# Softmax bias bands on VectorE out of PSUM, all low halves on GpSimd, and a new order of the attention pairs

## What was changed

The band multiply moves to VectorE and reads PSUM: ScalarE writes the exponential of a tile in two pieces, the part outside the band into `probs`, and the band back into its own PSUM bank, from where VectorE multiplies it by the bias into `probs`. The constant bias is now kept on one side of each tile only, so the bands are 218 or 346 columns wide. All low halves go to GpSimd, except for two in the last head. The scores rotate over three banks instead of two and wait for the band, not for the exponential. Projection 0 of pairs 3 to 7 (the columns `WQ`) is computed first by its high product alone, from which ScalarE casts the high part; then minus the high part (by a product with minus the identity) and all three products are summed, and ScalarE casts that rest to the low part, in place of VectorE's subtraction. Each pair's turned context is kept, and the output products of pairs 0 to 4 all run in pair 6.

```diff
+NEAR = 2 * FAR + P - 2
+EDGE = P - FAR + 1
+BAND = NEAR + 2 * EDGE
-FAR_ROWS = 4 * TPB
+FAR_ROWS = 2 * TPB
-POOL_LO = ((2, 3), (2, 3))
-POOL_LO_BUT_LAST, POOL_LO_LAST = ((), ()), ((), (1,))
-ACT_PARTS = ((0, 0), (0, 1))
+POOL_LO_LAST = (0, 2)
+ACT_PARTS = ((0, 0), (0, 1)) + tuple((n, 0) for n in range(3, PAIRS))
 def band_of(kt):
     first = P * kt - FAR + 1
-    q0, q1 = max(0, first), min(S, first + BAND)
-    return q0, q1, q0 - first
+    q0, q1 = (0 if kt < 2 else first), (first + NEAR if kt < 2 else S)
+    return q0, q1, q0 - first + EDGE
+def outer_of(kt):
+    q0, q1, _ = band_of(kt)
+    return (q1, S) if kt < 2 else (0, q0)
...
-        def st_bank(kt):
-            return bank[kt % 2]
+        def st_bank(n, hh, kt):
+            return bank[(8 * n + 4 * hh + kt) % 3]
+        ROUGH = twin[2]
...
# ScalarE
+            def exponential(n, hh, kt):
+                act.wait_ge(scores_done, 8 * n + 4 * hh + kt + 1)
+                if kt == 0 and n > 0:
+                    act.wait_ge(pv_done, 2 * n - 1 + hh)
+                o, (q0, q1) = (hh * TPB + kt) * S, outer_of(kt)
+                act.activation(probs[:, o + q0:o + q1], st_bank(n, hh, kt)[:, q0:q1], ACT.Exp)
+                q0, q1, _ = band_of(kt)
+                act.activation(st_bank(n, hh, kt)[:, q0:q1], st_bank(n, hh, kt)[:, q0:q1], ACT.Exp).then_inc(exp_done, 1)
...
+                pair_hi_part(it + 2, 0)
+                exponential(it, 0, 0)
+                lo_part(it + 2, 0)
...
# VectorE
             def band(n, hh, kt):
...
-                dve.tensor_tensor(probs[:, o + q0:o + q1], probs[:, o + q0:o + q1],
-                                  exp_bias[:, g2 - c0:g2 - c0 - (q1 - q0):-1], ALU.mult).then_inc(band_dve, 1)
+                dve.tensor_tensor(probs[:, o + q0:o + q1], st_bank(n, hh, kt)[:, q0:q1],
+                                  exp_bias[:, g2 - c0:g2 - c0 - (q1 - q0):-1], ALU.mult).then_inc(band_done, 1)
...
+            for it in range(1, LAST - 1):
+                tops(it + 1, 1)
+                reciprocals(it - 1, 0)
+                band(it, 0, 0)
+                normalise(it - 1, 0)
+                tops(it + 1, 2)
+                band(it, 0, 1)
+                band(it, 0, 2)
+                tops(it + 1, 3)
+                reciprocals(it - 1, 1)
+                band(it, 0, 3)
+                normalise(it - 1, 1)
+                pair_lo_part(it + 2, 1)
+                band(it, 1, 0)
+                tops(it + 2, 0)
+                band(it, 1, 1)
+                v_lo_part(it + 2)
+                band(it, 1, 2)
+                band(it, 1, 3)
...
# TensorE
             def scores(n, hh, kt):
                 idx = 8 * n + 4 * hh + kt
-                if idx >= 2:
-                    pe.wait_ge(exp_done, idx - 1)
+                if idx >= 3:
+                    pe.wait_ge(band_done, idx - 2)
...
+            for it in range(1, LAST - 1):
+                project_hi(it + 2, 0)
                 scores(it, 0, 0)
                 scores(it, 0, 1)
+                project_rest(it + 2, 0)
+                rough_scores(it + 1, 2)
                 scores(it, 0, 2)
                 scores(it, 0, 3)
+                project(it + 2, 1)
+                rough_scores(it + 1, 3)
+                attend(it - 1, 1)
                 scores(it, 1, 0)
+                turn_tops(it + 1)
+                rough_scores(it + 2, 0)
                 scores(it, 1, 1)
+                turn_context(it - 1)
                 scores(it, 1, 2)
+                project(it + 2, 2)
                 scores(it, 1, 3)
                 attend(it, 0)
+                rough_scores(it + 2, 1)
+            out_product(0)
+            scores(LAST - 1, 0, 0)
+            scores(LAST - 1, 0, 1)
+            out_product(1)
...
```

More of the change, by code:

```diff
@@ L65 @@
 WARM_HEAD = (11, 3, 2, 2, 4, 3)
-POOL_LO = ((2, 3), (2, 3))
-POOL_LO_BUT_LAST, POOL_LO_LAST = ((), ()), ((), (1,))
-ACT_PARTS = ((0, 0), (0, 1))
+POOL_LO_LAST = (0, 2)
+ACT_PARTS = ((0, 0), (0, 1)) + tuple((n, 0) for n in range(3, PAIRS))
 POOL_PARTS = ((1, 1),)
-DVE_BAND_LAST = (2, 3)
 FFN_ORDER = (2, 5, 0, 3, 1, 4)
 def pool_lo_tiles(n, hh):
-    return {PAIRS - 2: POOL_LO_BUT_LAST, PAIRS - 1: POOL_LO_LAST}.get(n, POOL_LO)[hh]
+    return POOL_LO_LAST if (n, hh) == (PAIRS - 1, 1) else tuple(range(TPB))
 def dve_lo_tiles(n, hh):
     return [kt for kt in range(TPB) if kt not in pool_lo_tiles(n, hh)]
[L90 to L95, removed]
 def lo_count(tiles, n, hh):
@@ L128, in shape_constants @@
     for j in range(TPB):
[L129 to L138, removed]
+        first, end = outer_of(j)
+        for part in range(2):
+            r = 2 * j + part
+            keyrows[1 + r, P * j:P * j + P] = 1
+            for h in range(H):
+                p = h * FAR_ROWS + r
+                select[bucket_of(FAR if j < 2 else -FAR), p] = 1
+                masks[p, part] = 1
+                masks[p, 2 + h] = 1
+                indicator[p] = (q >= first) & (q < end)
     return {"fixed": np.concatenate([np.eye(P, dtype=np.float32), masks], axis=1),
@@ L204, in adaln_program @@
         far_of = sb("far_of", [P, H])
-        far = sb("far", [P, 3 * 2])
-        far_hi = sb("far_hi", [P, 2], F16)
+        far = sb("far", [P, 3])
+        far_hi = sb("far_hi", [P, 1], F16)
         cT = sb("cT", [P, 3])
@@ L267, in adaln_program @@
         block = ctx.enter_context(nc.Block())
-        def st_bank(kt):
-            return bank[kt % 2]
[L272 to L283, removed]
+        def st_bank(n, hh, kt):
+            return bank[(8 * n + 4 * hh + kt) % 3]
+        TURN, PV, PROJ = bank[3], bank[6], bank[7]
+        FIRST_BANKS = bank[2:6]
+        ROUGH = twin[2]
         def pv_bank(n, hh):
-            return PROJ if n >= PAIRS - 2 and hh == 0 else PV
-        CTX_BANKS = (TURN, PROJ)
-        RESID_BANKS = (bank[3], bank[2])
+            return bank[1] if (n, hh) == (LAST, 1) else PV
+        WOUT, SPREAD_BANK = PROJ, bank[5]
+        CTX_BANKS = (bank[2], bank[0])
+        RESID_BANKS = (bank[4], bank[5])
         GATE_BANK, MOE_BANK = WOUT, PV
-        UP_BANKS = (bank[0], bank[1], TURN)
-        MOE_BACK = (PROJ, TURN)
-        LN_BANKS = ((bank[0], bank[1]), (PROJ, TURN))
+        UP_BANKS = (bank[0], bank[1], bank[2])
+        MOE_BACK = (TURN, bank[2])
+        LN_BANKS = ((bank[0], bank[1]), (TURN, bank[2]))
         LEFT, RIGHT = HALVES = slice(0, S // 2), slice(S // 2, S)
@@ L514, in far_constants @@
             def far_constants():
-                both, lo, rows = far[:, 0:2], far[:, 2:4], far[:, 4:6]
+                both, lo, rows = far[:, 0:1], far[:, 1:2], far[:, 2:3]
                 pool.wait_ge(far_step, 2)
@@ L550, in _, with lo @@
             lo_part(1, 1)
[L552 to L568, removed]
+            def lo(n, hh, kt):
+                o = (hh * TPB + kt) * S
+                pool.wait_ge(band_done, 8 * n + 4 * hh + kt + 1)
+                pool.tensor_tensor(probs_lo[:, o:o + S], probs[:, o:o + S],
+                                   probs[:, o:o + S].bitcast(BF16)[:, 1:2 * S:2],
+                                   ALU.subtract).then_inc(lo_pool, 1)
             def ffn_weights_lo(k):
@@ L593, in expert_constants @@
                 pool.tensor_scalar(b2g[:, :], gates[:, 1:2], b2_sum[:, 1:2], None, ALU.mult).then_inc(ffn_ready, 1)
-            for it in range(PAIRS):
+            lo(0, 0, 0)
+            lo(0, 0, 1)
+            lo(0, 0, 2)
+            lo(0, 0, 3)
+            lo(0, 1, 0)
+            pair_weights_lo(3)
+            lo(0, 1, 1)
+            lo(0, 1, 2)
+            lo(0, 1, 3)
+            for it in range(1, LAST - 1):
+                lo(it, 0, 0)
+                lo(it, 0, 1)
+                lo(it, 0, 2)
+                lo(it, 0, 3)
+                lo(it, 1, 0)
+                lo(it, 1, 1)
+                if it + 3 < PAIRS:
+                    pair_weights_lo(it + 3)
                 if it == 4:
                     gate_difference()
[L598 to L603, removed]
+                lo(it, 1, 2)
+                lo(it, 1, 3)
+            lo(LAST - 1, 0, 0)
+            lo(LAST - 1, 0, 1)
+            lo(LAST - 1, 0, 2)
+            lo(LAST - 1, 0, 3)
+            lo(LAST - 1, 1, 0)
+            lo(LAST - 1, 1, 1)
+            lo(LAST - 1, 1, 2)
+            lo(LAST - 1, 1, 3)
+            ffn_weights_lo(0)
+            lo(LAST, 0, 0)
+            lo(LAST, 0, 1)
+            lo(LAST, 0, 2)
+            lo(LAST, 0, 3)
+            lo(LAST, 1, 0)
+            lo(LAST, 1, 2)
             expert_constants()
@@ L664, in v_hi_part @@
             def v_hi_part(n):
+                if n == 0:
+                    act.wait_ge(ones_in_v, 1)
                 act.wait_ge(proj_done, nth(n, 2))
@@ L690, in context_out, with gate_diagonal, gate_weights, attention_out @@
                 act.wait_ge(ctxT_done, n + 1)
-                act.activation(ctxT[:, :], TURN[:, :], ACT.Copy).then_inc(ctx_out, 1)
```

(272 more changed lines are left out.)

114 lines of the change are left out of this document (25 added, 89 removed).

## The computation

```python
mod = (silu(c) @ wmod).reshape(6, 128)                      # sa, ca, ga, sb, cb, gb; the gates get |.| >= 0.25
h = layernorm(x) * (1 + ca) + sa
q, k, v = heads(h @ Wq), heads(h @ Wk), heads(h @ Wv)
weights = softmax(q @ k.T + rel_emb[bucket(key - query)])   # 512 x 512 for each head, no 1/sqrt(d)
x = x + ga * (merge(weights @ v) @ Wo)
h = layernorm(x) * (1 + cb) + sb
x = x + gb * (routed_expert(h) + shared_expert(h))          # two routed experts, top 1, hidden width 512
```

## Where the time went without the edit

| what | before |
|---|---|
| time, median of 3 | 147.48 us |
| span of the profiled execution (slowest core) | 144.9 us |
| busy TensorE | 132.4 us (91%) |
| busy VectorE | 122.4 us (84%) |
| busy GpSimd | 99.6 us (69%) |
| busy ScalarE | 75.7 us (52%) |
| chain that ended last, by engine | TensorE 53%, VectorE 36%, issue 5%, ScalarE 3%, GpSimd 1% |

### Its profile

One profiled execution on the slowest core, in us unless ns is written; L12 is line 12 of the kernel. 1 busy time (PEld: TensorE's weight loads), 2 busy tenths in 40 slices (PEclk: granted clock), 3 DMA queues, 4 the chain that ended last, 5 costly groups with the idle time before them and its releaser, 6 DMA issues.

```text
span 144.9 us, 3506 instructions; the slowest of 8 cores (142.7 to 144.9 us)
## 1 busy us (share of the span) xinstructions
PE 132.4 (91%) x1328; PEld 72.4 (50%) x1331; DVE 122.4 (84%) x209; ACT 75.7 (52%) x149; POOL 99.6 (69%) x130
## 2 busy tenths in 40 slices
PE   6989999997979999999999899979599999999982
PEld 2433344372645647537457364556375894344430
DVE  1767979899999999999998999999995968796432
ACT  5136557847455564755945737737426511475530
POOL 1416055999999899999999999967927999000000
PEclk9999999999999999999999999999959999999999
DMA  4996899698028878595611840950000000000002
GB/s 117 192 199 216 172 199 210 140 270 191 19 49 174 199 182 180 117 223 117 155 44 43 175 98 1 204 106 1 0 5 0 0 5 0 0 0 2 5 0 72
DMA packets 11345, 14.78 MB, mean 102 GB/s; under 512 B 1408, under 2 KB 7968, under 8 KB 11328
## 3 DMA queue, kind: packets, MB, share of 16 engines
q1 hardware_dynamic: 11040, 14.33, 43.7%
q10 hardware_dynamic: 288, 0.23, 0.9%
HBM read 7.69 MB, written 0.55 MB: 57 GB/s over the span
## 4 chain that ended last, share of the span: by engine, by line
PE 53%; DVE 36%; issue 5%; ACT 3%; POOL 1%; DVEq 0%; ACTq 0%; POOLq 0%
DVE probs_lo L925 15%; DVE row_max L908 12%; PE twin L1068 5%; PE twin L1197 5%; PE twin L1208 5%; PE twin L1180 4%; PE twin L1291 3%; DVE v_lo L936 3%; PE twin L1241 2%; PE twin L1243 2%; PE twin L1242 2%; PE twin L1456 2%; PE twin L1442 2%; PE twin L1458 2%; PE twin L1445 2%
## 5 line engine op out<-in xcount | busy, mean ns | idle before, releaser
L561 POOL TENSOR_TENSOR probs<-probs,exp_bias 128x218 f32<-128x218 f32 (+1 forms) x62 | 43.1, 717 | 8.4 <-ACT probs L657 8.2
L657 ACT ACTIVATE probs<-twin 128x512 f32<-128x512 f32 x64 | 36.1, 595 | 13.2 <-PE twin L1208 12.7
L925 DVE TENSOR_TENSOR probs_lo<-probs 128x512 f16<-128x512 f32 x39 | 39.4, 1039 | 0.5 <-POOL probs L561 0.5
L908 DVE TENSOR_REDUCE row_max<-twin 128x2 f32<-128x1024 f32 x28 | 34.0, 1217 | 2.1 <-PE twin L1180 2.0
L566 POOL TENSOR_TENSOR probs_lo<-probs 128x512 f16<-128x512 f32 x25 | 33.5, 1359 | 0.1
L1241 PE MATMUL twin<-v_hi,probs 128*128 128x65 f16 x240 | 24.1, 196 | 2.9 <-DVE probs_lo L925 1.8
L1241 PEld LDWEIGHTS twin<-v_hi,probs 128*128 128x128 bf16 x240 | 22.3, 99 | 5.7 <-DVE probs_lo L925 3.1
L1197 PE MATMUL twin<-op_a 128*128 128x512 f16 x64 | 24.9, 389 | 0.0
L1208 PE MATMUL twin<-op_b 81*128 81x512 f16 x64 | 24.8, 388 | 0.0
L1243 PE MATMUL twin<-v_hi,probs_lo 128*128 128x65 f16 x240 | 24.1, 195 | 0.0
L1242 PE MATMUL twin<-v_lo,probs 128*128 128x64 f16 x240 | 24.1, 195 | 0.0
(11 more groups left out here) (161 smaller groups left out, 238.0 us busy)
## 6 DMA issues: line engine op xcount, KB each, us to landing
op_a<-parts SPq DMA_DIRECT2D x32, 128.0 KB, 2.6
exp_bias<-bias_scratch SPq DMA_DIRECT2D x8, 308.0 KB, 4.5
op_b<-parts SPq DMA_DIRECT2D x16, 128.0 KB, 2.9
w_raw<-in_w SPq DMA_DIRECT2D x7, 256.0 KB, 5.4
w_raw<-in_w SPq DMA_DIRECT2D x2, 768.0 KB, 7.0
x<-in_x SPq DMA_DIRECT2D x1, 256.0 KB, 3.3
w_raw<-in_w SPq DMA_DIRECT2D x2, 128.0 KB, 5.4
op_b<-const_keyrows SPq DMA_DIRECT2D x1, 256.0 KB, 7.5
```

What stands on the lines that cost most here:

```text
L561: pool.tensor_tensor(probs[:, o + q0:o + q1], probs[:, o + q0:o + q1], exp_bias[:, g2 - c0:g2 - c0 - (q1 - q0):-1], ALU.mult).then_inc(ban ...
L657: act.activation(probs[:, o:o + S], st_bank(kt)[:, :], ACT.Exp).then_inc(exp_done, 1)
L908: dve.reduce_max(row_max[:, t:t + TPB + 1:TPB], s_twin(n, t)[:, :].rearrange("p (h c) -> p h c", c=S), AXX).then_inc(top_done, 2)
L925: dve.tensor_tensor(probs_lo[:, o:o + S], probs[:, o:o + S], probs[:, o:o + S].bitcast(BF16)[:, 1:2 * S:2], ALU.subtract).then_inc(lo_dve, 1)
```

## Timing with the edit

Change in run time: -2.9%.

The kernel takes 142.95 us after the change (median of 4 runs, 142.57 to 143.34); the kernel before took 147.34 us beside it. The ratio is 0.971, with a 95% interval of 0.968 to 0.974: 4.4 us faster. In some executions cores are granted a lower clock and take longer; the ratios here leave these out. The profiled execution spans 141.0 us on its slowest core, against 144.9 us before.

The account below looks back on a forecast made before the run. Between the first and last pair TensorE, VectorE and GpSimd were taken as full. Five pairs at -0.9 us give -4.5, pairs 6 and 7 0, handshakes cost 1: -3.5 us, so 144.0 us, range 140.0 to 148.8.

Parts of the forecast that it names:

- VectorE loses 4.9 us per pair and gains eight bands of 0.38 or 0.51 us: VectorE, middle pair: four low halves and a projection's low part go, eight bands cost 3.6 us; net -1.3 us.
- GpSimd's low halves get shorter once VectorE's no longer run beside them: GpSimd, middle pair: eight low halves are 10.9 us even at today's 1.357 us each, and should get shorter.
- TensorE gets two products of 0.22 us and gives 1.06 us away, 0.6 less: TensorE, middle pair: two more 512-column products, its output product moved to pair 6; -0.6 us.
- A middle pair shrinks by 0.9 us, 4.5 over five: Pairs 1 to 5: each 0.6 to 1.3 us shorter, taken as 0.9, or 4.5 us in all.
- Pairs 6 and 7 stay, and 1 us goes to new handshakes: Pair 6: five output products, 5.3 us, come; VectorE's low halves, 8.5 us, leave. Both pairs 0; handshakes cost 1 us.
- The way to the other side: Scores wait for VectorE's band: half a microsecond per pair beyond the gain, pair 6 3 us longer, ending near 150 us.
- The minus-identity costs two products, and a cast for which ScalarE has room: Projection 0: two more 0.22 us products on TensorE; ScalarE, busy 8.31 of 13 us, has room for the cast.

Follow-up runs that it names:

- the later place: Changed kernel with projection 0 of pairs 3 to 7 whole after two tiles of scores, its low part subtracted by VectorE: 151.61 us, ratio 1.023.

## Looking back

### Why the prediction was right

The kernel became faster mainly because VectorE and GpSimd were full and are no longer. With all low halves on GpSimd and 32 columns left of each band, and otherwise the old order, the kernel before fell to 0.985 of its time (two executions), its pair 1 from 13.34 to 11.08 us and its pairs 3 to 5 from 11.65, 11.83 and 12.30 us to 11.60 each, with TensorE busy throughout. TensorE's sequence then sets the pace, and it became shorter too: after the whole change pairs 1, 3 and 4 take 11.06, 11.12 and 11.07 us and pair 5 11.73. Of the 1.9 us that pairs 3 to 5 lost together, the relief gives 1.0 and the new sequence 0.9. TensorE went from 53% to 78% of the chain that ended last.

- *VectorE loses 4.9 us per pair and gains eight bands of 0.38 or 0.51 us.* The bands measured 0.376 and 0.510 us. In pairs 3 to 5 VectorE's busy time fell from 34.07 to 30.26 us, 1.27 a pair where 1.3 was forecast.
- *GpSimd's low halves get shorter once VectorE's no longer run beside them.* 1.357 us became 1.039, and all 62 lie between 1.036 and 1.042 us; before, they ran from 1.031 to 1.546. The order of starting decided there: the 18 that started while a low half of VectorE was running took 1.367 to 1.546 us, the other seven 1.031 to 1.040, though VectorE started one beside six of these. By the Trainium skill, in SBUF — State Buffer, "Who interferes with whom", a VectorE instruction with two SBUF inputs contends with a GpSimd instruction that reads SBUF, and one with at most one SBUF input, outside the two-port modes, doesn't. The trace agrees: VectorE's low half reads SBUF twice, its band reads PSUM and SBUF.
- *TensorE gets two products of 0.22 us and gives 1.06 us away, 0.6 less.* 11.60 us in the relieved kernel before and 11.06 in the changed one are 0.54 apart. Pair 1 had no output product to give away. Without the relief this was worth nothing: with only the output products late, the kernel before took 146.77 us, ratio 0.998.
- *A middle pair shrinks by 0.9 us, 4.5 over five.* On the two profiled cores pairs 1 to 5 went from 61.83 to 56.24 us, 5.6 us or 1.1 a pair; on the mean of all eight cores they lost 4.8 us, near the forecast. Part of the difference is a transfer of 4.79 us on the profiled core's chain before, in a pair that took 12.71 us there and 11.65 on three other cores. The gain isn't even, though: in the mean, pair 1 lost 2.0 us and the other four 0.6 to 0.8 each. The 12.30 us taken for the length of one pair were pair 5's alone. That five times 0.9 comes so near is partly luck.
- *Pairs 6 and 7 stay, and 1 us goes to new handshakes.* Pairs 6 and 7 lost 0.4 us; pair 0 got 2.1 us longer on the profiled core (1.3 in the mean), more than the 1 us put aside. VectorE sits idle for 0.9 us there until the bias has arrived, and its bands stand behind row maxima of 1.2 us and low parts of 0.7, while the scores, which before waited only for the exponentials, wait for the bands. The sum of the three stages is -3.9 us, against -3.5 predicted: 1.1 us more gained in pairs 1 to 5 and 1.1 us more lost in pair 0, so the two errors cancel.
- *The way to the other side: every delay of VectorE stalls TensorE through the scores' wait.* This wait is real, and the third bank keeps it away after pair 0: TensorE's weight loads waited 2.9 us in all for bands, 2.2 of them between 18 and 36 us, that is, around pair 0. With two banks and the rest of the change the kernel took 157.53 us (ratio 1.066), about 14 us more than with three, and the weight loads waited 21.4 us. The prediction had put this way near 150 us.
- *The minus-identity costs two products, and a cast for which ScalarE has room.* Here the account had the wrong side: it priced the two products only as a cost in TensorE's time. Without them, and with VectorE subtracting, the kernel took 147.86 us (ratio 1.003) with the projection at the pair's start and 151.61 us (1.023) in the later place, about 5 and 8 us more than the change. What they buy, by the waits of these two kernels, is that the first part needs neither GpSimd's low weights nor VectorE, and that the bank comes free by ScalarE.

So the relief is the main cause of the gain, and TensorE's shorter sequence adds to it once the others are relieved. The old order could use the relief with two banks and without the minus-identity, as its scores waited for the exponentials alone. With the band between the exponential and the next scores, and in the new order, nothing was left of the gain without the third bank, nor in either of the two orders tried without the minus-identity. These values can't be added up, since each is measured with the others in place. With the swap of bands and low halves undone and everything else kept, the kernel took 159.1 us and GpSimd was busy for 50.85 of 51 us in the middle pairs. Its bands were wider there than before the change, and pair 6 alone took 4.7 us longer than before while GpSimd had room, so that this figure is not the price of the swap alone. What the new orders by themselves are worth wasn't measured.

### What to carry to other kernels

Where two engines are full, taking work from a third brings nothing, and once they are relieved the third's sequence is the pace: work out both paces, pair by pair: here 11.65 to 13.34 us with the engines full, 11.60 by TensorE's old sequence and 11.06 by its new one. Moving a step into a PSUM bank's life (here the band, between the exponential and the next scores) can need a further bank: here the matmuls waited 21.4 us with two banks and 2.9 with three. Two more products on a full TensorE can be cheap if they free a shared bank earlier and by an engine that has time.

### What the runs showed of the hardware

- ScalarE's exponential cut in two costs 0.77 us (0.307 and 0.464 us for 166 and 346 columns) instead of 0.594 us for 512: about 0.18 us for the second start.
- VectorE's multiply of PSUM by SBUF stayed between 0.354 and 0.519 us over all 64 bands, with GpSimd at work beside it. VectorE's low half, with both inputs in SBUF, had run from 0.677 to 1.545 us in the kernel before.
- GpSimd's multiply in SBUF took 1.045 us on average for 346 columns with the swap undone, where 308 had taken 0.773 before: 35% more for 12% more columns. Other instructions ran beside it, and no run separates what they cost.
